# Value projection inside the retention steps, gathers issued earlier, and one-hot tables paired in half precision

### What does this kernel compute?

```python
# layer 0: lightning attention, 16 heads; 32 experts of 176, 4 per token; a shared expert of 352
# layer 1: retention, 16 heads of 16 values, projections q, k, v, gate of 256 x 256;
#          64 experts of 88, 8 per token; a shared expert of 88
scores = sigmoid(x @ router.T)              # T x E
topk_idx = top_k(masked(scores + bias), K)  # 4 of 8 groups are left in
topk_w = scores[topk_idx] / sum * 2.5
oh = one_hot(topk_idx, E)                   # the place of each token in its expert's rows
pos = cumsum(oh) - oh
y = (silu(rows @ w_gate) * (rows @ w_up)) @ w_down   # for each expert, its gathered rows
out = x + attention + sum_k topk_w * y[place] + shared(x)
```

### What was edited?

- The one-hot tables are stored as [column pair][index][2], the counter holds each number twice, and the compared values are written in half precision. One tensor-tensor compare makes a quarter of a table, in place of one instruction for each column. The place matmuls read every second element of a pair.
- The value projection of the retention leaves the router of layer 1. Each retention step makes its own 128 x 256 part, with weights in a copy of their own, and ACT copies it out of PSUM. The gate's projections and the shared expert's first matmuls of layer 1 stand ahead of the place matmuls.
- The logits of one group of tokens stand right behind the transposes of the next group.
- The first eight gathers read their indices from the token list itself. In layer 0 the sixth product of the shared expert stands behind the third gather. In layer 1 the shared expert's products on DVE stand ahead of the first part of the weights.
- The eight retention steps of PE are written out, where a loop ran before.

```diff
-    put("iota", np.broadcast_to(np.arange(P, dtype=np.float16).view(f), (P, P // 2)))
+    put("iota", np.broadcast_to(np.repeat(np.arange(P, dtype=np.float16), 2).view(f), (P, P)))
...
+        iota2 = const[:, CONST["iota"][0]:CONST["iota"][1]].bitcast(F16)
+        iota16 = iota2.rearrange("p (i two) -> p i two", two=2)[:, :, 0]
...
+        w_late = carve(ND * D, "p (k n) -> p k n", k=ND)
...
+            sp.dma_start(w_late, dram["w_ret"][:, :, 2, :]).then_inc(ld_late, 16)
...
-                    if past(q, r, 1):
-                        pool.wait_ge(idx_ready[l], j)
-                    if past(q, r, UNROLL):
-                        pool.wait_ge(xgT_psum[l], j - UNROLL + 1)
+                    if past(q, r, UNROLL + 1):
+                        pool.wait_ge(idx_ready[l], j - UNROLL)
+                    pool.wait_ge(xgT_psum[l], j - UNROLL + 1)
                     pool.tensor_copy(token_idx[:, r:r + 1], tokens[:, bass.ds(j, 1)]).then_inc(idx_ready[l], 1)
 
                 def gather(q, r, last):
-                    if not (last and r == UNROLL - 1):
+                    first = not past(q, r, UNROLL)
+                    if last and r == UNROLL - 1:
+                        pool.wait_ge(idx_ready[l], m.tiles - UNROLL)
+                    elif not first or r == UNROLL - 1:
                         index(*shift(q, r, 1))
-                    else:
-                        pool.wait_ge(idx_ready[l], m.tiles)
+                    if l == 0 and first and r == 3:
+                        shared0(5, 6)
+                    rows_of = tokens if first else token_idx
                     pool.indirect_dma_start(xg[:, r, :], None, xn_d[l][:, :],
-                                            bass.IndirectOffsetOnAxis(ap=token_idx[:, r:r + 1], axis=0)).then_inc(x_gathered[r], 16)
+                                            bass.IndirectOffsetOnAxis(ap=rows_of[:, r:r + 1], axis=0)).then_inc(x_gathered[r], 16)
 
                 pool.wait_ge(tokens_ready[l], 1)
                 pool.wait_ge(xn_stored[l], 16)
-                index(0, 0)
...
-            shared0()
+            shared0(0, 5)
...
             copy_xnT(1)
             scores(MOE[1], scratch1)
 
             a.wait_ge(ld_ret, 16 * 7)
-            for i in range(16):
-                s, f, half = i // 4, i // 2 % 2, i % 2
+            for i in range(12):
+                s, f, half = (0, 1, 3)[i // 4], i // 2 % 2, i % 2
+                cols = slice(half * HALF, (half + 1) * HALF)
                 a.wait_ge(rproj_done, i + 1)
-                if s == 2:
-                    n = 2 * (i % 4)
-                    if n == 0:
-                        a.wait_ge(xn_stored[1], 16)
-                    ins = a.activation(rv_tok[:, n:n + 2, :].rearrange("p n d -> p (n d)"), bank[i % 4][:, :], ACT.Copy)
-                else:
-                    cols = slice(half * HALF, (half + 1) * HALF)
-                    dst, func = (rqk[:, s, f, cols], ACT.Identity) if s < 2 else (gate[:, f, cols], ACT.Silu)
-                    ins = a.activation(dst, bank[i % 4][:, :], func, bias=b_ret[:, s, f:f + 1])
-                ins.then_inc(rproj_read, 1)
+                dst, func = (rqk[:, s, f, cols], ACT.Identity) if s < 2 else (gate[:, f, cols], ACT.Silu)
+                a.activation(dst, bank[i % 4][:, :], func, bias=b_ret[:, s, f:f + 1]).then_inc(rproj_read, 1)
             shared(MOE[1])
             experts(MOE[1])
...
+                a.activation(rv_tok[:, bass.ds(j, 1), :].rearrange("p a d -> p (a d)"), bank[2][:, D:2 * D], ACT.Copy)
                 own = bass.AP(tensor=arena, offset=rv_own_at + r * H1 * STRIP, ap=[[ARENA, P], [2 * STRIP, HH], [STRIP + DK, 2], [1, DK]])
-                a.activation(own, rv_tok[:, bass.ds(j, 1), :].rearrange("p a (s o d) -> p (a s) o d", s=HH, o=2), ACT.Copy).then_inc(rtok_done, 1)
+                a.activation(own, bank[2][:, D:2 * D].rearrange("p (s o d) -> p s o d", s=HH, o=2), ACT.Copy).then_inc(rtok_done, 1)
...
+                def equal(out, width, first, last, values):
+
+                    counter = iota2[:, 0:2 * width].rearrange("p (i two) -> p i two", two=2).unsqueeze(1)
+                    shape = [P, (last - first) // 2, width, 2]
+                    mine = values[:, first:last].rearrange("p (c two) -> p c two", two=2).unsqueeze(2)
+                    return tt(by_two(out, width)[:, first // 2:last // 2], counter.to_broadcast(shape), mine.to_broadcast(shape), ALU.is_equal)
...
-                    step(tt(pick, iota16[:, 0:E].unsqueeze(1).to_broadcast([P, NC, E]), s["top_f"].unsqueeze(2).to_broadcast([P, NC, E]), ALU.is_equal))
+                    step(equal(s["pick"], E, 0, NC, s["top16"]))
...
+                def times(first, last, values):
+
+                    for k in range(K // 2):
+                        ins = tt(wide4[:, first:last, k], pick4[:, first:last, k], values[:, first:last, :].unsqueeze(3).to_broadcast([P, last - first, E, 2]), ALU.mult)
+                    step(ins)
...
+                if l == 0:
+                    step(equal(s["at_tile"], 64, 0, NC, s["hi16"]))
+                tile_of = s["at_tile"] if l == 0 else s["pick"]
                 for n in range(NT):
                     cols = slice(n * K * 64, (n + 1) * K * 64)
-                    if l == 0:
-                        for c in range(n * K, (n + 1) * K):
-                            dve.tensor_scalar(at_tile[:, c, :], iota16[:, 0:64], s["hi_f"][:, c:c + 1], cst("token")[:, n:n + 1], ALU.is_equal, ALU.mult)
-                    else:
-                        dve.tensor_scalar(s["at_tile"][:, cols], s["pick"][:, cols], cst("token")[:, n:n + 1], None, ALU.mult)
+                    dve.tensor_scalar(s["at_tile"][:, cols], tile_of[:, cols], cst("token")[:, n:n + 1], None, ALU.mult)
                 for part in range(PLACE_PARTS):
-                    for c in range(part * NC // PLACE_PARTS, (part + 1) * NC // PLACE_PARTS):
-                        ins = dve.tensor_scalar(at_place[:, c, :], iota16, s["lo_f"][:, c:c + 1], None, ALU.is_equal)
-                    ins.then_inc(places_ready[l], 1)
+                    equal(s["at_place"], P, part * NC // PLACE_PARTS, (part + 1) * NC // PLACE_PARTS, s["lo16"]).then_inc(places_ready[l], 1)
...
-                    weights(0)
                     for half in range(2):
                         dve.wait_ge(sh_silu_done[1], half + 1)
                         dve.tensor_tensor(act_s[1][:, half, :], silu_s[1][:, half, :], up_s[1][:, half, :], ALU.mult).then_inc(sh_act_done[1], 1)
+                    weights(0)
...
+                    if g >= 1:
+                        beside(g - 1)
+
+            def logits(l, g):
+
+                E = MOE[l].E
+                if g == 0:
+                    pe.wait_ge(ld_router, 32 * (l + 1))
+                pe.wait_ge(xnT_ready[l], g + 1)
+                for n in (2 * g, 2 * g + 1):
+                    for k in range(ND):
+                        ins = pe.matmul(bank[4][:, n * E:(n + 1) * E], xnT[:, k, n * P:(n + 1) * P], router_w[:, k, 0:E],
+                                        start=(k == 0), stop=(k == ND - 1))
+                if g == 3:
+                    ins.then_inc(logits_ready[l], 1)
...
-                    ins = pe.matmul(tokens_at(l), s["at_place"][:, c * P:(c + 1) * P], s["at_tile"][:, c * 64:(c + 1) * 64],
+                    column = lambda v, width: s[v].rearrange("p (c i two) -> p c two i", i=width, two=2)[:, c // 2, c % 2, :]
+                    ins = pe.matmul(tokens_at(l), column("at_place", P), column("at_tile", 64),
...
+            def gate_and_shared():
+                retention_projections(8, 12)
+                pe.wait_ge(rproj_read, 12)
                 for half in range(2):
                     shared_up(1, half, 0, 1)
+
+            def shared1_down():
+
                 pe.wait_ge(tokens_ready[1], 1)
                 for half in range(2):
                     shared_down(1, half)
 
-            router(MOE[1], scratch1, lambda: retention_projections(0, 8), lambda: retention_projections(8, 16), shared1)
+            router(MOE[1], scratch1, lambda: retention_projections(0, 8), gate_and_shared, shared1_down)
...
+                    pe.transpose(bank[2][:, f * P:(f + 1) * P], rk_dec[:, r, f, :], ident)
+                values = bank[2][:, D:2 * D]
+                pe.matmul(values, cst("ones")[0:1, :], b_rv, start=True, stop=False)
+                for k in range(ND):
+                    ins = pe.matmul(values, late_x(j, k), w_late[:, k, :], start=False, stop=(k == ND - 1))
                 ins.then_inc(rt_done, 1)
...
+            pe.wait_ge(ld_late, 32)
             turn(0, 0)
             pe.wait_ge(y_ready[1], MOE[1].tiles)
             scores(0, 0)
-            steps(pe, NT, retention, PAIR)
+            for j in range(NT):
+                retention(j // PAIR, j % PAIR, j >= NT - PAIR)
```

(76 more changed lines are left out.)

35 lines of the change are left out of this document (19 added, 16 removed).

### Where does the old version spend its time?

How to read it: one execution, slowest core, us unless ns; L and a number is a source line. 1 busy time by engine, 2 the same in 40 slices (tenths; PEclk the granted TensorE clock), 3 DMA queues, 4 the chain that set the end, 5 groups by cost and what they waited for, 6 DMA issues and landing times.

```text
span 749.2 us, 14603 instructions
## 1 busy us (share of the span) xinstructions
PE 665.8 (89%) x3598; PEld 483.4 (65%) x3598; DVE 550.9 (74%) x1453; ACT 271.7 (36%) x593; POOL 398.6 (53%) x523
## 2 busy tenths in 40 slices
PE   8976999998988889998998998889989999888834
PEld 5534777776766667676776766654568888655533
DVE  5873998996867786687787877759866566767766
ACT  2212555554544533433343341122333444322102
POOL 5418544443401664584673757400287788277772
PEclk8998999999999999999999999979999999866667
DMA  7969899999994820111102000010059999533332
GB/s 255 276 110 253 254 325 333 343 348 256 312 268 139 228 92 9 63 59 46 63 14 84 21 15 29 22 56 1 5 162 311 365 368 367 177 105 100 99 104 92
DMA packets 75384, 122.35 MB, mean 163 GB/s; under 512 B 11505, under 2 KB 51026, under 8 KB 75090
## 3 DMA queue, kind: packets, MB, share of 16 engines
q1 hardware_dynamic: 46738, 76.27, 32.7%
q0 software_dynamic: 10752, 29.37, 14.0%
q10 hardware_dynamic: 17856, 16.26, 6.7%
HBM read 99.85 MB, written 22.01 MB: 163 GB/s over the span
## 4 chain that ended last, share of the span: by engine, by line
PE 53%; POOL 15%; issue 14%; DMA 9%; DVE 6%; ACT 1%; SPq 0%; POOLq 0%; DVEq 0%; ACTq 0%
PE bank L1623 13%; PE bank L1647 8%; DMA ring_dn<-in_w_dn 6%; PE bank L1750 5%; POOL xg L751 4%; PE bank L1699 4%; POOL y_sb L751 4%; PE bank L1795 3%; PE bank L1613 3%; PE bank L1548 3%; PE bank L1633 2%; PE bank L1729 2%; PE bank L1714 2%; PE bank L1732 2%; POOL arena L700 2%
## 5 line engine op out<-in xcount | busy, mean ns | idle before, releaser
L614 POOL DMA_INDIRECT xg<-xn_d,token_idx x128 | 125.8, 983 | 43.0 <-POOL token_idx L607 24.5
L1623 PE MATMUL bank<-ring_up,xgT 128*128 128x176 f32 (+1 forms) x384 | 96.4, 373 | 6.5 <-DMA ring_dn<-in_w_dn 3.6
L685 POOL TENSOR_TENSOR xg<-xg,const 128x512 f32<-128x512 f32 x40 | 44.1, 1104 | 104.9 <-ACT xg L866 104.9
L607 POOL COPY token_idx<-tokens 128x1 int32 (+1 forms) x128 | 31.1, 243 | 94.2 <-DVE tokens L1139 48.3
L1180 DVE TENSOR_TENSOR act<-silu_g,bank 128x176 f32<-128x176 f32 (+1 forms) x128 | 37.2, 291 | 57.8 <-ACT silu_g L802 48.7
L1623 PEld LDWEIGHTS bank<-ring_up,xgT 128*128 128x128 f32 x384 | 64.3, 193 | 23.4 <-issue 8.8
L787 ACT ACTIVATE xgT<-bank 128x256 f32<-128x256 f32 x128 | 48.9, 383 | 61.6 <-PE bank L1613 54.3
L802 ACT ACTIVATE silu_g<-bank 128x176 f32<-128x176 f32 (+1 forms) x128 | 35.9, 280 | 77.0 <-PE bank L1623 74.1
L1187 DVE COPY y_sb<-bank 128x256 f32<-128x256 f32 x128 | 53.2, 416 | 4.1 <-PE bank L1647 1.9
L1613 PE MATMUL bank<-const,xg 128*128 128x128 f32 x256 | 50.3, 279 | 5.3 <-DMA xg<-xn_d,token_idx 5.3
L865 ACT ACTIVATE xg<-bank 64x512 f32<-64x512 f32 x40 | 23.7, 593 | 79.3 <-PE bank L1699 79.3
(11 more groups left out here) (240 smaller groups left out, 1652.8 us busy)
## 6 DMA issues: line engine op xcount, KB each, us to landing
y_d<-y_sb ACTq DMA_DIRECT2D x124, 128.0 KB
ring_up<-in_w_up SPq DMA_DIRECT2D x65, 176.0 KB, 6.5
ring_up<-in_w_up SPq DMA_DIRECT2D x32, 352.0 KB
arena<-in_w_up SPq DMA_DIRECT2D x32, 352.0 KB
ring_dn<-in_w_dn SPq DMA_DIRECT2D x65, 96.0 KB, 5.2
arena<-in_w_qkv SPq DMA_DIRECT2D x8, 768.0 KB, 4.4
ring_dn<-in_w_dn SPq DMA_DIRECT2D x32, 192.0 KB
arena<-in_w_dn SPq DMA_DIRECT2D x32, 192.0 KB
```

What stands on the lines that cost most here:

```text
L614: pool.indirect_dma_start(xg[:, r, :], None, xn_d[l][:, :], bass.IndirectOffsetOnAxis(ap=token_idx[:, r:r + 1], axis=0)).then_inc(x_gather ...
L685: pool.tensor_tensor(swap[:, b, :], swap[:, b, :], cst("sin")[:, half * HALF:(half + 1) * HALF], ALU.mult).then_inc(sin_done, 1)
L1623: ins = pe.matmul(bank[2 + b][:, 0:2 * I], xgT[:, b, k * P:(k + 1) * P], expert_weights(l, r)[0][:, k * 2 * I:(k + 1) * 2 * I], start=(k = ...
```

### How fast was the old version?

| what | value |
| --- | --- |
| time, median of 3 runs | 751.52 us |
| the profiled execution, its time / its span | 751.15 / 749.2 us |
| PE busy | 665.8 us (89%) |
| DVE busy | 550.9 us (74%) |
| POOL busy | 398.6 us (53%) |
| ACT busy | 271.7 us (36%) |
| chain that ended last | PE 53%, POOL 15%, issue 14%, DMA 9%, DVE 6% |

### What did the forecast say?

The list of tokens in both routers, for which the experts' gathers and weight loads wait, was taken to set the end; 7 (layer 0) + 13 (layer 1) - 8 (retention) = 12 us gained, so 739 us, between 730 and 749.

### Did it help?

The edit saved 2.9% of the run time.

| | before | after |
| --- | --- | --- |
| median time (4 runs each) | 752.33 us (747.3 to 758.03) | 729.92 us (729.2 to 735.62) |
| ratio after to before, 95% interval | | 0.9714 (0.9642 to 0.9787) |
| profiled execution: time / span | 751.15 / 749.2 us | 735.62 / 733.8 us |
| PE / DVE / POOL busy in the span | 665.8 / 550.9 / 398.6 us | 659.1 / 538.2 / 391.9 us |

The kernel became 22.4 us faster by the medians. The profiled execution after is the slowest one of that kernel; the others lie between 729.2 and 730.4 us. So the two traces differ by 15.4 us only.

The account below looks back on a forecast made before the run.

Parts of the forecast that it names:

- Layer 1, 13 us: Router of layer 1: place matmuls about 9 us earlier without the value projection, experts begin about 13 us earlier.
- The price of the tables: DVE's table in layer 1, 10.49 us, should halve and not hold up the place matmuls.
- Layer 0, 6 to 7 us: Router of layer 0: PE sets the list at about 45 us, experts begin some 8 us earlier; 6 to 7 gained.
- The retention, 8 us lost: Eight tiles of values cost PE 20 us in the retention, idle time may take 12, so 8 us are lost.

### Why the prediction had the right sign and was 9 us short

The forecast was 739 us (730 to 749), a gain of 12. Measured were 729.92 us, at the lower edge of that range, and a gain of 22.4 by the medians; the chance of a gain over 2% had been put at 0.41.

**The main cause.** The value projection held PE in front of the place matmuls of layer 1, on whose list of tokens the gathers of all experts wait. Taken out of there it freed 13.4 us of PE, and the short tables let DVE keep up. With the projection put back alone the kernel took 739.95 us in place of 729.92, and layer 1 lost 10.9 of the 12.6 us that it had won. With the old tables alone put back it took 738.14 us, and layer 1 lost about 6; the granted clock was lower there for a while (0.50 in place of 1.00), which may be a part of it. The two losses add up to more than was won: each part is worth its full price only beside the other. Not put back alone were the earlier logits, which brought the first routing step of DVE in layer 1 from 6.5 to 3.0 us after the norm, and the written-out steps of the retention; what they are worth by themselves is not shown.

**Layer 1, 13 us: right in its causes, and in its sum partly by luck.** The forecast took PE's block of values, part of the logits and the shared expert's matmuls off the way to the experts. It had the list come about 9 us earlier, the experts begin about 13 us earlier, and this gain pass on whole. The list came 11.9 us earlier, the first expert matmul 17.7, the last expert's end 11.8: both steps were larger, and 5.9 us were lost again, which the forecast did not have. They were lost in the first 50 us of the experts, in which PE did 112 of the 256 matmuls for gate and up (128 before); in the next 45 us it did 120 (121 before). In this stage PE waited 2.6 us for gathered rows, where it had not waited before, and the granted clock fell to 0.83 from 539 to 549 us, where it had been 1.00 throughout. How much each of these took is not separated.

**The price of the tables: right.** They were expected at half, by an all-half multiplication of 2.29 us. The pick, the table that says which expert each choice is, went from 4.42 us in the kernel before to 2.29, and layer 1's table from 10.49 to 4.63. The pick before:

```profile
511.64 4.42 DVE L1058 TENSOR_TENSOR arena<-const,arena 128x4096 f16<-128x4096 f16 x1
```

The halving of the pick agrees with the Trainium skill, "VectorE: DVE Perf Modes", section "What auto-detection actually checks": an instruction with two sources handles two elements at a time if every tensor is 16-bit with step 1. The pairs give the compared values such a step, and the 4.42 us pick had a float32 value in it.

**Layer 0, 6 to 7 us: right in size, though in single traces either of its two reasons was enough.** With layer 0's router put back as before the kernel took 736.79 us, 6.9 more. In the traces the list came 2.2 us earlier (at 48.3; forecast was about 45) and the first expert matmul 6.1 (forecast some 8). The forecast gave as a reason that the first gather stands behind POOL's sixth product of the shared expert. With the gathers alone put back the kernel took 729.92 us, no more than the changed one. The short tables had already brought that product forward, from 55.90 to 50.98 us. Nor were the short tables needed beside the early gathers: with the old tables put back in both layers the first expert matmul of layer 0 came at 62.9 us all the same, and its last expert ended at 226.9. So in single traces either part alone kept the early start. Which of the two would bring how much of the time by itself stays open: the end of layer 0's experts scatters by 8.5 us among traces of the same instructions.

**The retention, 8 us lost: wrong, and this is the step that failed.** The forecast priced the values on PE at 20 us, saw PE busy 16.43 of 20 us, let idle time take 12 and expected the retention to grow by the other 8. From the first gather of the sum of rows to the end of the kernel it took 96.3 us before (95.2 in a second trace) and 96.3 after. With the values' matmuls left out it took 95.3. So the values cost at most about 1 us and not 8. What fills this stretch are the 64 gathers, which POOL issues with 0.30 us between them: from the first to the end of the last they take 83.3 us before and 84.0 after. No run changed their pace, so that they set the length is read from the traces.

```profile
652.93 1.01 POOL L751 DMA_INDIRECT xg<-y_d,place  x1 [14.31 <-DMA y_d<-y_sb]
...
735.25 0.95 POOL L751 DMA_INDIRECT y_sb<-y_d,place  x1 [0.30 <-issue]
```

These are the first and the last one before. The timeline of the changed kernel shows where the values went:

```profile
690.46 1.22 PE L1850 MATMUL bank<-arena,const 1*128 1x256 f32 x2
...
691.61 2.08 PE L1852 MATMUL bank<-arena,xnT 128*128 128x256 f32 x4
...
692.42 0.48 DVE L1465 SCALAR_TENSOR_TENSOR x<-xg,weight,x 128x256 f32 x1 [3.77 <-DMA xg<-y_d,place]
...
693.61 4.00 PE L1863 MATMUL bank<-arena 32*128 32x256 f32 x16
```

DVE's sum (L1465) waited 3.77 us up to 692.42 for a gather. The next score matmuls of the retention (L1863) need PSUM that DVE reads only behind that sum, so PE stands at the same wait, and the values (L1850, L1852) run inside it. POOL's gathers pace DVE, and DVE paces PE. The groups of PE's instructions from the first gather to its last work on the group norm bear on the same (busy us, mean ns of one, idle time before them and its releaser), first in the changed kernel, then in the second trace of the kernel before:

```profile
L1863 PE MATMUL bank<-arena 32*128 32x256 f32 x112 | 20.4, 521 | 3.7 <-DVE arena L1432 3.1 <-DVE ring_up L1432 0.6
L1852 PE MATMUL bank<-arena,xnT 128*128 128x256 f32 x28 | 9.8, 482 | 0.0
...
L1850 PE MATMUL bank<-arena,const 1*128 1x256 f32 x14 | 5.9, 507 | 0.0
```

```profile
L1830 PE MATMUL bank<-arena 32*128 32x256 f32 x112 | 26.6, 589 | 8.4 <-DVE ring_up L1414 5.6 <-DVE arena L1414 2.8
```

The values and their bias row added 9.8 + 5.9 = 15.7 us of busy time. The wait of the scores for DVE fell from 8.4 to 3.7 us, and the same 112 score records fell from 26.6 to 20.4 us. Without the values' matmuls the scores took 26.7 us and waited 6.0: that is 8.6 us more, where 9.8 us of matmuls had been left out. A part of this is the granted clock: over this stretch it was 0.72 in the changed kernel and 0.66 in the two others. How much of the rest was time in which records counted as busy stood in line for DVE is not separated. The forecast took busy time for time that is not to be had. The Trainium skill, "Perfetto Trace Analysis", section "Identifying the Most-Contended Engine", says that the matmuls' busy share is not a good measure of how close a kernel is to its roofline. Here it was no measure of PE's room either: 15.7 us went in and the stage stayed 96.3 us long.

Added up: 12.6 us from layer 1, 6.9 from layer 0 and about nothing lost make 19.5, beside 22.4 by the medians and 21.5 by the ratio. What is left of 2 to 3 us is within the scatter of the kernel before (740.6 to 756.27 in 13 runs beside the experiments).

### What carries over to other kernels?

Work that nothing needs soon should not stand, in program order, ahead of what a later stage waits for; look for the stage that waits on another engine at a steady beat and put it there. To see whether there is room, ask what the engine waits for at each step and who paces that, and don't subtract its busy time from the window. When two engines arrive at a point at about the same time, shortening one of them shows nothing, so shorten both and price them together.

### What did the runs show of the hardware that was not expected?

After a short wait PE's granted clock was at times half of what it had been, and the next block took up to nearly twice as long; the same instructions did not always do so. In layer 0 PE waits 3.38 us for the sixth product of the shared expert and then runs 24 shared matmuls. In the changed kernel these took 8.60 us; in a run that leaves out the values' matmuls of the retention, and whose layer 0 has the same instructions, they took 5.46 after a wait of 3.39:

```profile
53.33 5.46 PE L1593 MATMUL bank<-arena 128*128 128x256 f32 x24 [3.39 <-POOL arena L657]
```

The granted clock in these stretches, in the changed kernel and then in that run:

```profile
54.00:58.00 4.00, 4.00 (x10) 3.19 (x10) 2.30 (x2) 0.00 (x0) 3.39 (x3) 0.50 0.99 278
58.00:62.00 4.00, 4.00 (x15) 3.31 (x15) 0.75 (x2) 0.00 (x0) 1.47 (x2) 0.74 1.06 279
```

```profile
54.00:58.00 4.00, 4.00 (x21) 3.49 (x20) 2.69 (x4) 0.00 (x0) 3.39 (x3) 1.00 1.00 281
58.00:62.00 4.00, 3.75 (x18) 2.59 (x17) 1.43 (x4) 1.77 (x5) 3.37 (x6) 1.00 1.06 273
```

At 0.50, the lower of its two levels, for a part of the block, it costs 3.1 us more, and the first expert matmul comes at 63.0 us in place of 59.5. With the old tables put back the same happened in layer 1: PE waited for DVE three times (1.45, 1.96 and 1.56 us, from 517 us on), the clock was 0.93 from 516 to 520 us and 0.50 from 520 to 532, and 16 shared matmuls took 7.16 us in place of 3.69. What decides it was not tried.
